# Casting x to f16 in chunks of two groups, on two engines, in a spectral convolution

### What does this kernel compute?

```python
n = 64
H = _hadamard(n)
f1 = jnp.einsum('bchw,wk->bchk', x, H)          # x: (32, 256, 64, 64) f32
f2 = jnp.einsum('bchw,hk->bckw', f1, H)
f3 = v[:, None, None, :, :] * f2[None]          # v: (2, 64, 64)
f4 = jnp.einsum('poc,pbchw->pbohw', W, f3)      # W: (2, 256, 256)
f5 = jnp.sign(f4) * jnp.maximum(jnp.abs(f4) - T[:, None, None, :, :], 0.0)
f6 = f5.sum(axis=0)
f7 = jnp.einsum('bchw,wk->bchk', f6, H) / n
f8 = jnp.einsum('bchw,hk->bckw', f7, H) / n
return f8 + x
```

### Which lines change?

The f16 cast of x covers a chunk of two groups (128x1024) in one instruction, done in even passes alone. The chunks in the last of the four slots, from group 20 on, are cast by GpSimd, in front of the subtraction that makes their rests; the others by ScalarE. The ring of hi and lo buffers grows from four to six groups; to make room for it, matrices needed only at the start are placed in the memory of `over`.

```diff
-    XH = 4
+    XH = 6
...
-        vt_nat = sb("vt_nat", [L, L], f32)
-        h32 = sb("h32", [L, L], f32)
-        h32q = sb("h32q", [L, L], f32)
-        h128 = sb("h128", [L, L], f32)
-        ident = sb("ident", [L, L], f32)
+        h32, h32q, h128, ident, vt_nat = [over[:, q // 4, q // 2 % 2, q % 2 * L:(q % 2 + 1) * L] for q in range(5)]
...
+        def on_gpsimd(n):
+            return n // CPC % XS == XS - 1 and n >= AT_X_LO
+
+        def cast_before(n, gpsimd):
+            return sum(on_gpsimd(i) == gpsimd for i in range(0, n, CPC))
...
         @block.scalar
             def x_hi(n):
-                b, g = divmod(n, G)
-                k = g // CPC
-                if g % CPC == 0:
-                    act.wait_ge(xin_in[k % XS], 16 * (NCH // XS * b + k // XS + 1))
-                wait_count(act, step1_done, n + 1 - XH)
-                nc.scalar.copy(xhi[:, n % XH, :, :].rearrange("p c j -> p (c j)"),
-                               xin[:, k % XS, g % CPC * TPB:(g % CPC + 1) * TPB, :].rearrange("p c j -> p (c j)")
-                               ).then_inc(xhi_ready, 1)
+                slot = n // CPC % XS
+                act.wait_ge(xin_in[slot], 16 * (n // CPC // XS + 1))
+                wait_count(act, step1_done, n + CPC - XH)
+                nc.scalar.copy(xhi[:, n % XH:n % XH + CPC, :, :].rearrange("p q c j -> p (q c j)"),
+                               xin[:, slot, :, :].rearrange("p c j -> p (c j)")).then_inc(xhi_scalar, 1)
...
             for n in range(ALL + TAIL):
                 if 0 <= n - 1 < ALL:
                     from_step3(n - 1, 1)
-                if n + AT_X_HI < ALL:
+                if n % CPC == 0 and n + AT_X_HI < ALL and not on_gpsimd(n + AT_X_HI):
                     x_hi(n + AT_X_HI)
                 if n < ALL:
                     from_step3(n, 0)
...
         @block.gpsimd
+            def x_hi(n):
+                slot = n // CPC % XS
+                pool.wait_ge(xin_in[slot], 16 * (n // CPC // XS + 1))
+                wait_count(pool, step1_done, n + CPC - XH)
+                nc.gpsimd.tensor_copy(xhi[:, n % XH:n % XH + CPC, :, :].rearrange("p q c j -> p (q c j)"),
+                                      xin[:, slot, :, :].rearrange("p c j -> p (c j)")).then_inc(xhi_gpsimd, 1)
+
             def x_lo(n):
-                pool.wait_ge(xhi_ready, n + 1)
+                if on_gpsimd(n):
+                    pool.wait_ge(xhi_gpsimd, cast_before(n // CPC * CPC, True) + 1)
+                else:
+                    pool.wait_ge(xhi_scalar, cast_before(n // CPC * CPC, False) + 1)
...
                 if n < ALL:
                     f6_hi(n)
+                if n % CPC == 0 and n + AT_X_LO < ALL and on_gpsimd(n + AT_X_LO):
+                    x_hi(n + AT_X_LO)
                 if n + AT_X_LO < ALL:
                     x_lo(n + AT_X_LO)
```

More of the change, by code:

```diff
@@ L112, in spectral_conv_kernel @@
         h32x_ready = sem("h32x_ready")
-        xhi_ready = sem("xhi_ready")
+        xhi_scalar = sem("xhi_scalar")
+        xhi_gpsimd = sem("xhi_gpsimd")
         xlo_ready = sem("xlo_ready")
@@ L169, in store_y @@
                 sp.dma_start(out_v[b, :, q, :], xy[:, k % XS, :, :]).then_inc(y_out[k % XS], 16)
-            sp.dma_start(h32[:], h_outer).then_inc(h32_in, 16)
+            sp.dma_start(h32, h_outer).then_inc(h32_in, 16)
             for n in range(0, CPC * XS, CPC):
                 load_xin(n)
-            sp.dma_start(ident[:], eye).then_inc(consts_in, 16)
-            sp.dma_start(h128[:], h_inner).then_inc(consts_in, 16)
+            sp.dma_start(ident, eye).then_inc(consts_in, 16)
+            sp.dma_start(h128, h_inner).then_inc(consts_in, 16)
             for c in range(CA):
@@ L261, in _ @@
                     mm = nc.tensor.transpose(ps[:, W_BANK + half, po * L:(po + 1) * L],
-                                             w_nat[:, po // HALF, po % HALF, half * L:(half + 1) * L], ident[:])
+                                             w_nat[:, po // HALF, po % HALF, half * L:(half + 1) * L], ident)
             mm.then_inc(w_turned, 1)
             pe.wait_ge(vt_in, 32)
-            nc.tensor.transpose(ps[:, VT_BANK, 0:L], vt_nat[:], ident[:]).then_inc(vt_turned, 1)
+            nc.tensor.transpose(ps[:, VT_BANK, 0:L], vt_nat, ident).then_inc(vt_turned, 1)
             for n in range(CONSTS_AT, G):
@@ L328, in _ @@
             act.wait_ge(h32_in, 16)
-            nc.scalar.copy(h32xh[:], h32[:]).then_inc(h32x_ready, 1)
-            for n in range(XH):
+            nc.scalar.copy(h32xh[:], h32).then_inc(h32x_ready, 1)
+            for n in range(0, XH, CPC):
                 x_hi(n)
@@ L333, in _ @@
                 f1_hi(n)
-                x_hi(n + XH)
+                if n % CPC == 1:
+                    x_hi(n - 1 + XH)
             act.wait_ge(consts_in, 16 * (2 + CA))
-            nc.scalar.copy(h32h[:], h32q[:]).then_inc(h_ready, 1)
-            nc.scalar.activation(h128h[:], h128[:], ACT.Copy, scale=H_SCALE).then_inc(h_ready, 1)
+            nc.scalar.copy(h32h[:], h32q).then_inc(h_ready, 1)
+            nc.scalar.activation(h128h[:], h128, ACT.Copy, scale=H_SCALE).then_inc(h_ready, 1)
             act.wait_ge(w_turned, 1)
@@ L346, in _ @@
                 f1_hi(n)
-                x_hi(n + XH)
+                if n % CPC == 1 and n - 1 + XH < AT_X_HI and not on_gpsimd(n - 1 + XH):
+                    x_hi(n - 1 + XH)
             f2_hi(0)
```

### What does the profiler show before the change?

The page is one execution under the profiler, slowest core; times in us unless marked ns, Lnnn a source line. Parts: engine busy times, 40 slices in busy tenths (PEclk is TensorE's granted clock), DMA queues, the critical chain, the costliest instruction groups (busy, mean ns, idle before and its releaser), DMA issues.

```text
span 2406.6 us, 54169 instructions
## 1 busy us (share of the span) xinstructions
PE 2341.6 (97%) x19465; PEld 1396.9 (58%) x19465; DVE 2165.9 (90%) x4098; ACT 2335.9 (97%) x5127; POOL 2080.4 (86%) x2052
## 2 busy tenths in 40 slices
PE   6899999999999999999999999999999999999995
PEld 4455565556555655555556555655565556555553
DVE  4799999999999999999999999999999999999985
ACT  7999999999999999999999999999999999999983
POOL 6988888888888888888888888888888888888861
PEclk8999999999999999999999999999999999999997
DMA  5255655655656556556565565565655655656446
GB/s 146 80 171 167 181 173 170 184 166 177 180 166 182 174 170 184 168 175 179 166 182 173 171 183 166 177 179 167 182 173 170 184 167 176 179 167 181 141 114 175
DMA packets 800312, 407.01 MB, mean 169 GB/s; under 512 B 12464, under 2 KB 800048, under 8 KB 800048
## 3 DMA queue, kind: packets, MB, share of 16 engines
q1 hardware_dynamic: 800048, 403.56, 56.8%
HBM read 269.29 MB, written 134.22 MB: 168 GB/s over the span
## 4 chain that ended last, share of the span: by engine, by line
ACT 86%; PE 6%; issue 5%; DVE 3%; DMA 0%; POOL 0%; SPq 0%; ACTq 0%
ACT over L318 20%; ACT under L320 18%; ACT ps L317 13%; ACT f1hi L302 10%; ACT f2hi L307 9%; ACT f7hi L326 8%; ACT xhi L295 7%; PE ps L228 1%; PE ps L231 1%; PE ps L229 1%; DVE f7lo L399 1%; PE ps L242 1%; DVE over L386 1%; DVE f2lo L378 1%; PE ps L250 0%
## 5 line engine op out<-in xcount | busy, mean ns | idle before, releaser
L454 POOL TENSOR_TENSOR f<-over,under 128x512 f32<-128x512 f32 x512 | 651.8, 1273 | 271.6 <-DVE over L393 271.6
L228 PE MATMUL ps<-wTlo,f2hi 128*128 128x512 f16 x2048 | 777.0, 379 | 12.3 <-DVE f2lo L378 12.3
L229 PE MATMUL ps<-wThi,f2hi 128*128 128x512 f16 x2048 | 776.9, 379 | 0.0
L386 DVE SCALAR_TENSOR_TENSOR over<-ps,vt,over 128x256 f32<-128x256 f32 x1024 | 495.6, 484 | 191.5 <-ACT under L320 188.7
L231 PE MATMUL ps<-wThi,f2lo 128*128 128x512 f16 x2048 | 609.6, 379 | 0.0
L320 ACT ACTIVATE under<-ps,neg_vt 128x256 f32<-128x256 f32 x1024 | 604.6, 590 | 0.0
L446 POOL TENSOR_TENSOR xlo<-xin,xhi 128x512 f16<-128x512 f32 x512 | 593.5, 1161 | 10.8 <-ACT xhi L295 10.8
L318 ACT ACTIVATE over<-ps,neg_vt,vt 128x256 f32<-128x256 f32 x1024 | 597.7, 584 | 0.0
L471 POOL TENSOR_TENSOR f6lo<-f,f6hi 128x512 f16<-128x512 f32 x512 | 593.8, 1160 | 0.1
L317 ACT ACTIVATE ps<-ps,vt 128x256 f32<-128x256 f32 x1024 | 484.5, 473 | 21.3 <-PE ps L231 18.4
L393 DVE SCALAR_TENSOR_TENSOR over<-ps,neg_vt,over 128x256 f32<-128x256 f32 x1024 | 486.8, 475 | 0.7
(11 more groups left out here) (33 smaller groups left out, 3622.8 us busy)
## 6 DMA issues: line engine op xcount, KB each, us to landing
xin<-in_x_dram SPq DMA_DIRECT2D x256, 512.0 KB, 4.3
xy<-in_x_dram SPq DMA_DIRECT2D x256, 512.0 KB, 6.5
out_dram<-xy SPq DMA_DIRECT2D x256, 512.0 KB, 5.4
under<-in_W_dram SPq DMA_DIRECT2D x2, 256.0 KB, 3.2
h<-in_h_outer_dram SPq DMA_DIRECT2D x1, 64.0 KB, 1.8
ident<-in_eye_dram SPq DMA_DIRECT2D x1, 64.0 KB, 5.6
h<-in_h_inner_dram SPq DMA_DIRECT2D x1, 64.0 KB, 4.0
h32q<-in_h_outer_dram SPq DMA_DIRECT2D x4, 16.0 KB, 3.1
```

What stands on the lines that cost most here:

```text
L228: nc.tensor.matmul(bank, f2hi[:, n % 2, k, half, :], wTlo[:, half, :], start=(half == 0), stop=False)
L229: nc.tensor.matmul(bank, f2hi[:, n % 2, k, half, :], wThi[:, half, :], start=False, stop=False)
L454: nc.gpsimd.tensor_tensor(f6[:, n % 2, :, :].rearrange("i k o -> i (k o)"), over[:, n % FR, :, :].rearrange("i k o -> i (k o)"), under[:, ...
```

### What were the times without the change?

| what | value |
| --- | --- |
| median of three runs | 2407.12 us |
| profiled execution | 2408.38 us, its span 2406.6 us |
| TensorE busy | 2341.6 us (97%) |
| ScalarE busy | 2335.9 us (97%) |
| VectorE busy | 2165.9 us (90%) |
| GpSimd busy | 2080.4 us (86%) |
| granted TensorE clock, 100 to 2300 us | 1.00 |
| DMA engines, mean busy share 100 to 2300 us | 0.56 to 0.59 |
| L295, cast of x, 128x512 | 512 times, 644 ns each |
| L464, GpSimd's cast f6hi, 128x512 | 512 times, 611 ns each |
| L454, GpSimd's wait for VectorE before it | 271.6 us in 512 groups |
| groups per time, 500 to 2000 us | 330 or 331 in 1500 us |

### What happened to the run time?

New time over old: 1.0304, so slower.

The changed kernel takes 2479.26 us (median, 2478.06 to 2479.72) against 2407.06 us before: ratio 1.0304, 95% interval 1.0289 to 1.0319. It is 72.2 us or 3.0% slower. Its profiled execution has a span of 2477.9 us; from 500 to 2000 us it works off 320 groups where the kernel before did 331, so a pass takes 4.69 us instead of 4.53.

A forecast was written before the change was run, and what follows sets the result against it. It took ScalarE, without idle time, and a ring of waits, about 4.5 us a group, as bounds. To 2407.06 us it added 69 for double casts, minus some 20, giving 2455 us, range 2375 to 2488.

The forecast's parts named there:

- a ring of waits: Steady loop: k=1 step-3 activations, add_high, f7_lo, step 4, step 3 of k=1, activations again; about 4.5 us, without x's cast.
- the average load of ScalarE: ScalarE's cast time per group, averaged, falls from 0.52 to 0.33 us; groups without a cast can't win back the delay.
- the double cast holds ScalarE for 0.88 us: ScalarE's 1024-element cast in even groups, estimated at 0.88 us, between 0.75 and 1.04; one single cast takes 0.52.
- the delay enters the ring: In groups with a double cast, ScalarE's k=0 falls behind; 0.36 us more reaches the ring through ScalarE and VectorE.
- 192 double casts times 0.36 is 69 us: Main cost claimed: 192 of 512 groups have 0.36 us more from ScalarE's double cast, 69 us in all.
- some 20 for small gaps, the shortest rounds and a cheaper fill: Deduction from the 69 us: small gaps, the mean's 0.02 us excess over shortest rounds, and a cheaper fill; some 20 us.
- GpSimd's cast fits: GpSimd's cast, about 1.15 us every eight groups, fits its idle 0.47 us a group and xlo's three-group lead.
- The rival: Ring has more give; ScalarE's saved 0.19 us per group counts until TensorE binds at 4.37; near 2330 us; 0.27 faster.

### Why was the prediction right?

The forecast was 2455 us, between 2375 and 2488, slower; measured were 2479.26. The main cause: ScalarE casts two groups at once in one pass instead of one in each. A pass with the double cast takes 4.89 us instead of 4.53, the next one 4.58, and passes without a cast get nothing back. With ScalarE's casts put back to one group per pass, and all else as changed (every fourth chunk on GpSimd, six buffers, matrices moved), the kernel took 2406.6 us, against 2479.3 changed and 2407.1 before: the whole loss of 72 us.

- Step: a ring of waits comes round once a group, and the cast of x is not in it. Right. The ring: step-3 activations of k=1, VectorE's first addition and then its f7_lo, TensorE's step 4 and step 3 of k=1, the activations again, 4.5 us. The pass from which the prediction read it takes 4.61 us and is one of the longer ones, one in 16; the shortest take 4.51. In the kernel with single casts and GpSimd's chunks, passes without any cast on ScalarE took 4.51 or 4.52 us (one in 16 of all passes 4.60), one with a cast 4.52 or 4.53. With f7_lo ahead of the addition of k=1, which cuts the ring, such light passes fell to 4.36 us, and the same change of casts cost 12.9 us (2412.7 against 2399.8) instead of 72.
- Step: the average load of ScalarE counts for nothing here. Right: its busy time fell from 2335.9 to 2303.2 us and the kernel took 72 us more. The engine's 97% did not show that two bounds had nearly the same length, its own work of about 4.5 us a pass and the ring.
- Step: the double cast holds ScalarE for 0.88 us, between 0.75 and 1.04. It took 0.93, start to start, 0.41 more than a single cast of 0.52. Instruction for instruction it saves 0.11 us a chunk. The Trainium skill, on the page "ScalarE: Activation LUTs", section "What ACT_TABLE_LOAD costs", gives 186 ns and 0.833 ns per column for an activation with immediates and about 93 ns of overlap with the next one. An estimate from that page is 1.04 us long and 0.95 from start to start; the trace has 1.05 and 0.93 and so nearly agrees.
- Step: the delay enters the ring through ScalarE and through VectorE, which has no gap between its additions of k=0 and k=1. Right for ScalarE, wrong for VectorE. By the ends of its activations the pass with the double cast takes 4.96 us, which is ScalarE's own work with the longer cast, and the next one 4.51, which is the ring; by their starts it is 4.89 and 4.58. VectorE's addition of k=1 starts 0.03 us after the recorded end of ScalarE's third activation in all 320 passes from 500 to 2000 us. It starts 0.67 us after VectorE's own residual, where an instruction that waits for nothing starts after 0.60, so it was ScalarE's work that it waited for and not its own.
- Step: 192 double casts times 0.36 is 69 us, minus some 20 for small gaps, the shortest rounds and a cheaper fill. This is the mis-sized term, and why the forecast of 2455 lies 24 us low. Of the 192, 184 fall in the main loop; each pair of passes costs 0.40 (9.48 against 9.08, averages from 500 to 2000 us), so 184 x 0.40 is about 73 us, and the deduction of 20 wasn't there: the two passes of a chunk cast by GpSimd take 9.08 us on average, as two passes before, so they give nothing back, and the fill got dearer: pass 19 of the main loop starts at 119.4 us instead of 117.7.
- Step: GpSimd's cast fits. Right: it takes 1.04 us; GpSimd's wait before its next subtraction for f6 was gone once, 0.29 us in the group after and 0.45 again in the one after that. With every chunk on ScalarE instead, the kernel took 2500.9 us, 21.6 us more.
- The rival: TensorE could go at about 4.37 us a pass if the ring gave. It does, at 4.36, once the ring is cut. The way to a faster kernel was there, but the double casts block it: the pass that has one takes 4.89 us in either order. With single casts, GpSimd's chunks and the cut ring together the kernel took 2371.95 us, 1.3% less than before.

The Trainium skill, on the page "Perfetto Trace Analysis", section "Identifying the Most-Contended Engine", takes occupancy as a fair measure for ScalarE and VectorE of how close they are to their limit, and would have the most occupied engine optimized first. Here the measurement differs: with 124 casts of 0.52 us taken off ScalarE, which had shown no idle time from 500 to 2000 us, the time stayed at 2406.6 us against 2407.1 before, since the ring closed without them.

### What carries over to other kernels?

In a loop where each engine goes through a fixed order once a pass and runs only about 0.1 us ahead of the next, a pass costs the longest of several bounds, and passes with different bounds hardly average. Merging two instructions into one every other pass saves its fixed part and still loses, if it makes one pass longer than the ring and the other can't be shorter. Before taking work off the busiest engine, follow the waits once round: if the loop closes without that work, cut the ring first (here by moving one instruction in VectorE's order) and only then is the load worth moving.

### What did the runs show of the hardware that was not expected?

ScalarE's recorded durations are no measure of its cost when it is the bound, yet another engine waits for their end. In the kernel before with f7_lo moved ahead of the addition of k=1, where ScalarE never waits, the cast f2hi has a mean of 838 ns, and 622 ns in the kernel before, for the same 128x512 at the same distance of 0.47 us to the next instruction. The rows there, from 500 to 2000 us (busy us, mean ns):

```profile
L320 ACT ACTIVATE under<-ps,neg_vt 128x256 f32<-128x256 f32 x662 | 554.3, 837 | 0.0
...
L295 ACT CAST xhi<-xin 128x512 f16<-128x512 f32 x330 | 303.5, 920 | 0.0
...
L307 ACT CAST f2hi<-ps 128x512 f16<-128x512 f32 x331 | 277.4, 838 | 0.0
```

In the kernel with single casts, GpSimd's chunks and f7_lo moved ahead, the first activation's duration grows by 0.07 us from pass to pass while its starts are 4.46 us apart; when it stands at 0.74, they are 4.53 apart. The ends are 4.53 apart all the time. In the changed kernel VectorE's addition starts 0.03 us after the recorded end, whether the activation is recorded with 0.57 us or with 0.64. So the cost of an instruction is read from end to end, and the starts run ahead of the ends: this looks like a small backlog inside the engine, of about 0.3 us at most (0.74 against 0.45 after a wait), which fills while ScalarE is the bound and empties when it waits. What it consists of was not tried.
